# A selective scan on eight cores: two of sixteen states get their input from a matmul by a diagonal instead of from scaled and turned rows

## The chip, the cores and the metric

The kernel runs on all 8 cores of one Trainium2 chip. Each core runs the same program on its own four of 32 sequences; nothing is exchanged between cores. The metric is the time on the device, in microseconds, of the slowest core. Profiles are of one execution, on its slowest core (core 7 here). Engines are named as in the profile: PE is TensorE's matmul, PEld its weight load, DVE VectorE, ACT ScalarE, POOL GpSimd, SP SyncE.

## The reference

The input u is [32, 1024, 512]. Every row of 512 is normalised to xn. Two branches start from xn and are added to u:

```
# state space branch, 16 states, rank 64
x_dbl = xn @ W_x.T                                # [.., 96]: delta_r 64, B 16, C 16
delta = softplus(delta_r @ W_dt.T + b_dt)         # [.., 512]
A     = -exp(log_A)                               # [512, 16]
h[l, d, n] = exp(delta[l, d] A[d, n]) h[l-1, d, n] + delta[l, d] B[l, n] xn[l, d]
y[l, d]    = sum over n of h[l, d, n] C[l, n]  +  xn[l, d] D[d]
# linear branch, fake fp8 with one scale for all of xn and one for the weight
z = fp8(xn) @ fp8(weight).T + bias
out = u + y + z
```

The scan over l is the recursion in h; everything else is elementwise or a matrix product.

## The kernel before

**Stages.** Up to about 250 us each core reads all of u, since the fp8 scale needs the largest value of all of xn, and prepares weights. Then comes the scan stage, which the change touches. A core's four sequences are cut in halves of 512 positions: 8 chunks, K = 0 to 7. An even chunk (q = 0) is the first half of a sequence, an odd one the second half, whose scans start from the state that GpSimd kept of the chunk before.

**Slots.** Within a chunk the loops run over state n (16) and block c of 128 channels (4): 64 slots, slot = 4 n + c. Each engine has its own program over these slots, in the same order, tied by semaphores; no scheduler moves anything. What stands at which slot besides the scan work is in hand-written tables (PE_AT, ACT_AT, DVE_AT, TAKE_AT, PROJECT_AT, FFN_AT, D_AT, POOL_AT). Per slot:

- ScalarE makes avals = exp(delta A) for state n, block c (`decay`, L545; for slots 17 to 23 two per slot, for 24 to 30 none), and bT for state n + 1, row block c: delta x, positions on the partitions, 512 channels in the free dimension, times the column of B of that state (`make_bT`, L539). At slots 3, 4, 8 and 9 it also copies the turned xn of the next chunk (xnT, L512), at 19 the projected rows (dbl, L516), at 24, 25, 29 and 30 the softplus that makes delta (L525) between two table loads.
- TensorE turns four 128x128 blocks of bT into one PSUM bank (BP, L1095): the input of one scan, channels on the partitions and 512 positions in the free dimension. BP has two banks, so the group of a slot waits for the scan two slots before it (scan_done), and at c = 0 for bT_ready. Then it turns the finished products of three states before (LAG = 3) onto the output's accumulators Y (`add_up`, L1053), for which it waits for GpSimd (prod_done), and then does what the tables put at this slot: projections of the next chunk at slots 10, 12, 14, 16 (L979), two-part matmuls for delta (L966), the linear branch (L1072), D (`add_D`, L1062: four calls with xnT as stationary and a diagonal of D as moving operand).
- VectorE scans: h = avals h + BP along 512 positions (L891). It also has, for the next chunk, power at slots 2, 3, 7, 8 (L775, from the turned xn, after ScalarE's copy) and step at 11, 13, 15, 17 (L787); take_Y, the last chunk's output, ahead of the scans of slots 9 to 12 (L793); and `times_x` at 36, 39, 42, 45 (L768), which writes the next chunk's delta x into duT.
- GpSimd multiplies two blocks of h by C at a time (L471), in even chunks after a small copy of the last column (L469), and rounds for the fp8 branch at states 7, 9, 11 and 13 (L450, L456).

bT and avals have three buffers, h five. ScalarE's bT of state n waits until TensorE has read the one three states before (b_ready); its avals wait for the scan 12 slots before.

Of the kernel before, what the change touches and what calls it, by code (L numbers as in the profile page):

```python
# [9 lines left out]
ACT = mybir.ActivationFunctionType  # L10
AX_X = mybir.AxisListType.X

P = 128
NC = 4
# [3 lines left out]
NS = 16  # L18
# [4 lines left out]
NBP = 2  # L23
NA = 3
NB = 3
NM = 2
EPS = 1e-5
FP8_MAX = 448.0
# [77 lines left out]
class MiscEvents:  # L106
# [6 lines left out]
    def total(self, kind, bank):  # L113

        return (len(self.names[kind]) + NM - 1 - bank) // NM

    def before(self, kind, K, name):

        index = self.names[kind].index(name)
        if index >= NM:  # L120
            return kind, K, self.names[kind][index - NM]
        if kind == "pro":
            return None
        bank = index % NM
        earlier = ("pro", 0) if kind == "first" else ("first", 0) if K == 1 else ("mid", K - 1)
        return (*earlier, [n for i, n in enumerate(self.names[earlier[0]]) if i % NM == bank][-1])

    def at(self, kind, K, name):

        index = self.names[kind].index(name)  # L130
        bank = index % NM
        count = index // NM + 1
# [9 lines left out]
def build(nc, u, W_x, W_dt, b_dt, log_A, D_param, weight, bias, out):  # L142
# [16 lines left out]
    with ExitStack() as ctx:  # L159
        def sb(name, shape, dt=F32):  # L160
            return ctx.enter_context(nc.sbuf_tensor(name, shape, dt))

        def psum(name, shape, dt=F32):
            return ctx.enter_context(nc.psum_tensor(name, shape, dt))

        def sem(name):
            return ctx.enter_context(nc.semaphore(name))
# [7 lines left out]
        duT = sb("duT", [P, 2, NC, D])  # L175
        BT = sb("BT", [P, 2, NC, NS])
# [6 lines left out]

        bT = sb("bT", [P, NB, NC, D])
        avals = sb("avals", [P, NA, NC, L])
# [5 lines left out]
        ident = sb("ident", [P, P])  # L191
# [68 lines left out]
        BP = [psum(f"BP{j}", [P, L]) for j in range(NBP)]  # L260
# [52 lines left out]
        bT_ready = sem("bT_ready")  # L313
        a_ready = sem("a_ready")
        b_ready = sem("b_ready")
# [24 lines left out]
        def wait(eng, s, value):  # L340

            if value > 0:
                eng.wait_ge(s, value)
# [8 lines left out]
        def events(kind, slot):  # L352

            return [name for name in now(PE_AT, slot) if name in BODY[kind]]
# [128 lines left out]
        def _(act):  # L483
            a = nc.scalar
# [44 lines left out]
            def make_bT(Q, q, n, i):  # L529

                s = Q * NS + n
                if i == 0:
                    wait(act, b_ready, (s - NB + 1) * NC)
                    if n == 0:
                        act.wait_ge(BT_ready, Q + 1)
                        act.wait_ge(BT_scaled, 1)
                if n == 0:
                    act.wait_ge(duT_ready, NC * Q + i + 1)
                ins = a.activation(bT[:, s % NB, i], duT[:, q, i], ACT.Copy, scale=BT[:, q, i, n:n + 1])  # L539
                if i == NC - 1:  # L540
                    ins.then_inc(bT_ready, 1)

# [84 lines left out]
            for i in range(NC):  # L627
                make_bT(0, 0, 0, i)
# [30 lines left out]
        def _(dve):  # L659
# [13 lines left out]
            def take(kind, K, name):  # L673

                bank, count = misc.at(kind, K, name)
                dve.wait_ge(misc_ready[bank], count)
                return M[bank]
# [86 lines left out]
            def times_x(kind, K, Q, q, i):  # L764

                bank = take(kind, K, f"turn{i}")
                wait(dve, bT_ready, (Q - 1) * NS)
                v.tensor_tensor(duT[:, q, i], bank[:, :], xn[:, i], ALU.mult).then_inc(duT_ready, 1)  # L768

            def power(kind, K, Q, q, i):  # L770
# [145 lines left out]
        def _(pe):  # L916
            t = nc.tensor
# [24 lines left out]
            def event(kind, K, name, Q, q):  # L942

                what, i = parts(name)
                if what == "dbl" and kind != "pro":
                    return
                bank, ready = free(kind, K, name)
                if what == "xnT":
                    pe.wait_ge(xn_ready, Q + 1)
                    for j in range(NC):  # L950
                        last = t.transpose(bank[:, j * P:(j + 1) * P], xn[:, j, i * P:(i + 1) * P], ident[:, :])
                elif what == "dbl":
                    pe.wait_ge(Wx_ready, 1)
                    pe.wait_ge(xnT_ready, NC)
                    for c in range(NC):
                        last = t.matmul(bank[0:96, :], WxT[:, c], xnT[:, q, c], start=(c == 0), stop=(c == NC - 1))
                elif what == "BT":
                    pe.wait_ge(dbl_ready, Q + 1)
                    for j in range(NC):
                        last = t.transpose(bank[:, j * 96:(j + 1) * 96], dbl[0:96, j * P:(j + 1) * P], ident[0:96, 0:96])  # L960
                elif what == "pre":
                    if i == 0:
                        pe.wait_ge(dbl_ready, Q + 1)
                        pe.wait_ge(weights_turned, 2)
                        pe.wait_ge(bdt_loaded, 16)
                    last = t.matmul(bank[:, :], WdtT[:, i * P:(i + 1) * P], dbl[:, :], start=True, stop=True)  # L966
                elif what == "turn":
                    pe.wait_ge(delta_ready, NC * Q + NC)
                    for c in range(NC):
                        last = t.transpose(bank[:, c * P:(c + 1) * P], delta[:, q, c, i * P:(i + 1) * P], ident[:, :])  # L970
                last.then_inc(ready, 1)
# [85 lines left out]
            def add_D(K, q, i):  # L1057

                if K == 0:
                    pe.wait_ge(diagD_ready, NC)  # L1060
                for c in range(NC):
                    last = t.matmul(Y[i][:, c * P:(c + 1) * P], xnT[:, q, c, i * P:(i + 1) * P], diagD[:, c],  # L1062
                                    start=False, stop=False, skip_group_check=True)
                last.then_inc(D_added, 1)

            def add_ffn(K, q, i, half):

                pe.wait_ge(wq_ready, 1)
                pe.wait_ge(xq_ready, 2 * K + 2)
                pe.wait_ge(bias_ready, 1)  # L1070
                for c in (2 * half, 2 * half + 1):
                    t.matmul(Y[i][:, :], xq[:, q, c, i * P:(i + 1) * P], wq[:, c], start=False, stop=False,  # L1072
                             skip_group_check=True)
                if half == 1:
                    t.matmul(Y[i][:, :], one_r[:, 0:1].to_broadcast([2, P]), bias_r, start=False, stop=False,
                             skip_group_check=True).then_inc(ffn_added, 1)

            def add_up(K, n, i):

                if i == 0:  # L1080
                    pe.wait_ge(prod_done, 2 * (K * NS + n + 1))
                if n == 0:
                    wait(pe, y_taken, (K - 1) * NC + i + 1)
                turn_onto(i, h[:, (K * NS + n) % NH], n == 0).then_inc(sum_done, 1)

            def body(kind, K, q):
                for n in range(NS):
                    for c in range(NC):
                        unit = K * (NS * NC) + n * NC + c
                        buffer = (K * NS + n) % NB  # L1090
                        if c == 0:
                            pe.wait_ge(bT_ready, K * NS + n + 1)
                        wait(pe, scan_done, unit - NBP + 1)
                        for j in range(NC):
                            last = t.transpose(BP[unit % NBP][:, j * P:(j + 1) * P],  # L1095
                                               bT[:, buffer, j, c * P:(c + 1) * P], ident[:, :])
                        last.then_inc(b_ready, 1)
                        slot = n * NC + c
                        if n >= LAG:
                            add_up(K, n - LAG, c)  # L1100
                        elif kind != "first":
                            add_up(K - 1, n - LAG + NS, c)
                        if slot in D_AT:
                            add_D(K, q, D_AT.index(slot))
                        if slot in FFN_AT:
                            add_ffn(K, q, *divmod(FFN_AT.index(slot), 2))
                        for name in events(kind, slot):
                            event(kind, K, name, K + 1, 1 - q)
                        if kind != "last" and slot in PROJECT_AT:
                            projection(kind, K, K + 1, 1 - q, PROJECT_AT.index(slot))  # L1110

            for_chunks(pe, body)

            for n in range(NS - LAG, NS):
# [32 lines left out]
```

## Time and profile before

| | us |
|---|---|
| three runs, median (lowest to highest) | 983.04 (980.35 to 983.2) |
| the profiled execution: its own time | 980.03 |
| the profiled execution: span of its slowest core, 7 | 978.2 |
| spans of the other cores | 970.9 to 976.2 |

| busy on core 7 | us | share of the span |
|---|---|---|
| PE | 842.6 | 86% |
| PEld | 713.5 | 73% |
| DVE | 901.9 | 92% |
| ACT | 908.1 | 93% |
| POOL | 698.0 | 71% |

A busy time is the union of an engine's spans. Neighbouring instructions of ScalarE and VectorE overlap in their records, so the spacing of two starts is shorter than one instruction's duration. The ends of matmuls are modelled. The span leaves out some 2 us around the program, which the execution's own time holds.

### The profile page before, as it was taken

What the parts mean: (1) busy time and instruction counts of PE and PEld (TensorE: products, weight loads), DVE (VectorE), ACT (ScalarE), POOL (GpSimd) and SP (SyncE); (2) the same over time, 40 slices, a digit from 0 to 9 for tenths busy, and PEclk for the clock granted to TensorE, in tenths of its full rate; (3) what the DMA queues carried; (4) which work ended last, traced back from release to release, by engine and by line L of the source; (5) the groups of instructions that cost most, each with busy time, mean ns of one, the idle gap of its engine ahead of it and who ended that gap; (6) DMA issues with size and microseconds to landing.
All of it is one profiled execution on the core that took longest, in us unless ns stands there. A gap on an engine that the chain in (4) does not pass through costs nothing. (4 is left out here: it accounts for less than half of the span.)

```text
span 978.2 us, 17421 instructions; the slowest of 8 cores (970.9 to 978.2 us)
## 1 busy us (share of the span) xinstructions
PE 842.6 (86%) x6236; PEld 713.5 (73%) x6236; DVE 901.9 (92%) x942; ACT 908.1 (93%) x1720; POOL 698.0 (71%) x428
## 2 busy tenths in 40 slices
PE   3889988883489988997998899899979988997997
PEld 2778777773368876886787688768857876886786
DVE  2999999999899979999899999999999999998997
ACT  1889999999979998999999999999999999999992
POOL 0003000000489999999999999999999999999997
PEclk8886999997579989999999999999999999998999
DMA  8996899992002113311321231123114212111311
GB/s 243 323 339 228 288 323 339 344 335 85 11 33 89 44 44 98 99 44 51 101 79 44 81 105 46 53 93 93 45 45 126 65 48 88 54 41 48 98 58 61
DMA packets 40730, 118.13 MB, mean 121 GB/s; under 512 B 5091, under 2 KB 5091, under 8 KB 33478
## 3 DMA queue, kind: packets, MB, share of 16 engines
q1 hardware_dynamic: 40646, 117.04, 37.0%
q8 instruction: 50, 0.82, 0.3%
q14 instruction: 34, 0.28, 0.1%
HBM read 108.37 MB, written 8.65 MB: 120 GB/s over the span
## 5 line engine op out<-in xcount | busy, mean ns | idle before, releaser
L471 POOL TENSOR_TENSOR h<-h,crep 128x1024 f32<-128x1024 f32 x256 | 603.2, 2373 | 19.4 <-DVE h L891 8.9
L1095 PE MATMUL BP<-ident,bT 128*128 128x128 f32 x2048 | 327.7, 284 | 58.2 <-DVE h L891 42.4
L539 ACT ACTIVATE bT<-duT,BT 128x512 f32<-128x512 f32 x512 | 360.6, 713 | 8.4 <-PE BP L1095 7.6
L545 ACT ACTIVATE avals<-delta,Aneg 128x512 f32<-128x512 f32 x512 | 358.4, 713 | 0.1
L1095 PEld LDWEIGHTS BP<-ident,bT 128*128 128x128 f32 x2048 | 235.2, 144 | 152.6 <-DVE h L891 79.5
L891 DVE TENSOR_TENSOR_SCAN h<-avals,state,BP 128x512 f32<-128x512 f32 x256 | 309.9, 1262 | 18.2 <-PE BP L1095 14.1
L1053 PE MATMUL Y<-ident,h 128*128 128x128 f32 x2048 | 310.4, 276 | 10.5 <-POOL h L471 10.5
L891 DVE TENSOR_TENSOR_SCAN h<-avals,BP 128x512 f32<-128x512 f32 x256 | 296.8, 1205 | 22.6 <-PE BP L1095 20.7
L1053 PEld LDWEIGHTS Y<-ident,h 128*128 128x128 f32 x2048 | 242.5, 142 | 12.5 <-POOL h L471 12.4
L469 POOL COPY state<-h 128x2 f32<-128x2 f32 x128 | 24.5, 192 | 173.8 <-DVE h L891 172.9
L1032 PEld LDWEIGHTS BP<-xt 128*128 128x128 f32 x426 | 57.4, 206 | 41.4 <-ACT xt L556 40.8
L1032 PE MATMUL BP<-xt 128*128 128x2 f32 x426 | 60.5, 261 | 27.4 <-ACT xt L556 26.6
L837 DVE TENSOR_REDUCE bT<-h 128x3 f32<-128x1536 f32 (+1 forms) x32 | 61.0, 1921 | 0.5 <-ACT h L570 0.5
L440 POOL TENSOR_TENSOR shift<-shift,wq 128x2048 f32<-128x2048 f32 x1 | 4.1, 4083 | 80.0 <-DVE wq L817 80.0
L1022 PE MATMUL Y<-ident,avals 128*128 128x128 f32 x344 | 47.8, 296 | 9.4 <-DMA avals<-in_L_attn_u 9.3
L1022 PE MATMUL Y<-ident,h 128*128 128x128 f32 x364 | 51.5, 299 | 2.1 <-DMA h<-in_L_attn_u 2.1
L1022 PEld LDWEIGHTS Y<-ident,avals 128*128 128x128 f32 x344 | 43.2, 157 | 9.9 <-DMA avals<-in_L_attn_u 9.9
L1022 PEld LDWEIGHTS Y<-ident,h 128*128 128x128 f32 x364 | 47.0, 160 | 2.5 <-DMA h<-in_L_attn_u 2.3
L556 ACT ACTIVATE xt<-Y 128x384 f32<-128x384 f32 (+1 forms) x64 | 32.5, 508 | 9.5 <-PE Y L1022 9.5
L1072 PE MATMUL Y<-wq,xq 128*128 128x512 bf16 x128 | 38.1, 379 | 0.0
L456 POOL TENSOR_TENSOR xq<-shift,xq 128x1024 bf16<-128x1024 f32 x16 | 34.5, 2154 | 0.0
L450 POOL TENSOR_TENSOR shift<-xnT,xq 128x1024 f32<-128x1024 f32 x16 | 34.2, 2136 | 0.0
(167 smaller groups left out, 891.1 us busy)
## 6 DMA issues: line engine op xcount, KB each, us to landing
crep<-c_rows SPq DMA_DIRECT2D x128, 256.0 KB, 3.1
h<-in_L_attn_u SPq DMA_DIRECT2D x27, 1024.0 KB, 9.2
avals<-in_L_attn_u SPq DMA_DIRECT2D x26, 1024.0 KB, 9.6
duT<-in_L_attn_u SPq DMA_DIRECT2D x9, 1024.0 KB, 9.7
xt<-in_L_attn_u SPq DMA_DIRECT2D x8, 1024.0 KB, 7.3
out<-xt SPq DMA_DIRECT2D x7, 1024.0 KB, 5.8
delta<-in_L_ffn_weight SPq DMA_DIRECT2D x1, 1024.0 KB
out<-xt SPq DMA_DIRECT2D x4, 256.0 KB, 2.1
```

What stands on the lines that cost most here:

```text
L450: g.tensor_tensor(shift[:, cs], xnT[:, q, cs], xq[:, q, cs], ALU.add).then_inc(shifted, 1)
L456: g.tensor_tensor(xq[:, q, cs], shift[:, cs], xq[:, q, cs], ALU.subtract).then_inc(xq_ready, 1)
L471: g.tensor_tensor(hn, hn, crep[:, step % NCREP].unsqueeze(1).to_broadcast([P, NC // 2, L]), ALU.mult).then_inc(prod_done, 1)
L539: ins = a.activation(bT[:, s % NB, i], duT[:, q, i], ACT.Copy, scale=BT[:, q, i, n:n + 1])
L545: a.activation(avals[:, (K * NS + n) % NA, c], delta[:, q, c], ACT.Exp, scale=Aneg[:, c, n:n + 1]).then_inc(a_ready, 1)
L837: v.tensor_reduce(top_square[:, SC[b]:SC[b + 1]], squares(b)[:, 0:scalars[b]], AX_X, ALU.max).then_inc(squares_used, 1)
L891: v.tensor_tensor_scan(h[:, (K * NS + n) % NH, c], avals[:, (K * NS + n) % NA, c], BP[unit % NBP][:, :], initial, ALU.mult, ALU.add).then_ ...
L1022: last = t.matmul(Y[b % NC][:, k * P:(k + 1) * P], landing(b)[:, tile, c * P:(c + 1) * P], ident[:, :], is_transpose=True, start=(k == 0 a ...
L1032: last = t.matmul(BP[b % 2][:, 2 * k:2 * k + 2], folds[b % 2][:, k * P:(k + 1) * P], minus_share, start=True, stop=True)
L1053: last = t.matmul(Y[i][:, c * P:(c + 1) * P], blocks[:, c, i * P:(i + 1) * P], ident[:, :], is_transpose=True, start=(first and c == 0), s ...
L1072: t.matmul(Y[i][:, :], xq[:, q, c, i * P:(i + 1) * P], wq[:, c], start=False, stop=False, skip_group_check=True)
L1095: last = t.transpose(BP[unit % NBP][:, j * P:(j + 1) * P], bT[:, buffer, j, c * P:(c + 1) * P], ident[:, :])
```

## The change

For states 2 and 3 ScalarE no longer scales delta x (128 positions by 512 channels for each of four row blocks). It scales a 128x128 identity instead, so that bT holds a diagonal of B for each row block, in the first 128 of its 512 columns. TensorE then forms the same BP by a matmul: delta x as the stationary operand, which is turned by being stationary, and the diagonal as the moving one. The other 14 states are as before. TensorE now reads duT itself, so `times_x`, which writes the other half of duT, waits for TensorE's groups (b_ready) of the chunk before in place of ScalarE's bT (bT_ready).

```diff
+BY_DIAGONAL = (2, 3)
...
                 if n == 0:
                     act.wait_ge(duT_ready, NC * Q + i + 1)
-                ins = a.activation(bT[:, s % NB, i], duT[:, q, i], ACT.Copy, scale=BT[:, q, i, n:n + 1])
+                if n in BY_DIAGONAL:
+                    ins = a.activation(bT[:, s % NB, i, 0:P], ident[:, :], ACT.Copy, scale=BT[:, q, i, n:n + 1])
+                else:
+                    ins = a.activation(bT[:, s % NB, i], duT[:, q, i], ACT.Copy, scale=BT[:, q, i, n:n + 1])
...
                 bank = take(kind, K, f"turn{i}")
-                wait(dve, bT_ready, (Q - 1) * NS)
+                wait(dve, b_ready, (Q - 1) * NS * NC)
                 v.tensor_tensor(duT[:, q, i], bank[:, :], xn[:, i], ALU.mult).then_inc(duT_ready, 1)
...
                         for j in range(NC):
-                            last = t.transpose(BP[unit % NBP][:, j * P:(j + 1) * P],
-                                               bT[:, buffer, j, c * P:(c + 1) * P], ident[:, :])
+                            if n in BY_DIAGONAL:
+                                last = t.matmul(BP[unit % NBP][:, j * P:(j + 1) * P],
+                                                duT[:, q, j, c * P:(c + 1) * P], bT[:, buffer, j, 0:P],
+                                                start=True, stop=True)
+                            else:
+                                last = t.transpose(BP[unit % NBP][:, j * P:(j + 1) * P],
+                                                   bT[:, buffer, j, c * P:(c + 1) * P], ident[:, :])
                         last.then_inc(b_ready, 1)
```

## Rows read from the trace of the kernel before

**Rows 1.** Windows: busy us of PE, PEld, DVE, ACT, POOL; granted clock
```profile
619.17:707.27 88.10, 80.71 (x617) 67.15 (x615) 83.04 (x86) 88.05 (x144) 84.71 (x63) 1.00 0.22 70
707.27:796.60 89.33, 82.02 (x620) 67.22 (x618) 85.99 (x84) 89.02 (x146) 87.11 (x43) 1.00 0.25 75
...
251.50:277.00 25.50, 14.71 (x63) 11.46 (x64) 23.16 (x22) 18.94 (x32) 15.39 (x12) 0.57 0.06 21
```

**Rows 2.** Chain of waits, chunk 6: start, us, engine, tile, line
```profile
818.09 1.23 ACT avals L545 x2
```

**Rows 3.** Waits of chunks 1 to 6: total us, times, longest
```profile
ACT dbl L516 <- PE M L979: 3.3, 2, 2.4
```

**Rows 4.** Timeline of ScalarE, chunks 3 and 4: start, us, [idle before]
```profile
556.88 0.60 ACT L516 ACTIVATE dbl<-M 96x512 f32<-96x512 f32 x1 [0.82 <-PE M L979]
...
645.94 0.59 ACT L516 ACTIVATE dbl<-M 96x512 f32<-96x512 f32 x1
...
660.93 0.59 ACT L525 ACTIVATE delta<-M 128x512 f32<-128x512 f32 x1
```

**Rows 5.** Timeline of TensorE, chunk 4, slots 14 to 27
```profile
640.52 0.66 PE L1095 MATMUL BP<-ident,bT 128*128 128x128 f32 x4 [1.26 <-DVE h L891]
...
642.31 0.60 PE L1095 MATMUL BP<-ident,bT 128*128 128x128 f32 x4
...
644.34 1.02 PE L979 MATMUL M<-xnT,WxT 128*96 128x512 f32 x2
...
650.86 0.60 PE L1095 MATMUL BP<-ident,bT 128*128 128x128 f32 x4
...
659.43 1.02 PE L966 MATMUL M<-dbl,WdtT 128*128 128x512 f32 x2
```

**Rows 6.** Timeline of VectorE, chunk 4, slots 2 to 21
```profile
623.28 0.69 DVE L775 TENSOR_SCALAR xq<-M 128x512 uint16<-128x512 uint16 x1 [0.58 <-ACT xnT L512]
...
630.37 0.69 DVE L775 TENSOR_SCALAR xq<-M 128x512 uint16<-128x512 uint16 x1 [0.22 <-ACT xnT L512]
...
642.08 2.32 DVE L891 TENSOR_TENSOR_SCAN h<-avals,BP 128x512 f32<-128x512 f32 x2
...
651.57 1.22 DVE L891 TENSOR_TENSOR_SCAN h<-avals,BP 128x512 f32<-128x512 f32 x1 [0.39 <-PE BP L1095]
```

**Rows 7.** ScalarE's groups by line and shape: busy us, mean ns
```profile
L556 ACT ACTIVATE xt<-Y 128x384 f32<-128x384 f32 x43 | 20.4, 474 | 9.5 <-PE Y L1022 9.5
...
L556 ACT ACTIVATE xt<-Y 128x512 f32<-128x512 f32 x21 | 12.1, 578 | 0.0
```

**Rows 8.** Timeline of TensorE, chunk 2: one add_D, which issues four calls
```profile
498.58 1.06 PE L1062 MATMUL Y<-diagD,xnT 128*128 128x128 f32 x8
```

**Rows 9.** Timeline of TensorE, chunk 3: slots 15 and 16
```profile
553.67 0.60 PE L1095 MATMUL BP<-ident,bT 128*128 128x128 f32 x4
...
554.92 0.63 PE L1095 MATMUL BP<-ident,bT 128*128 128x128 f32 x4 [0.22 <-DVE h L891]
```

**Rows 10.** Timelines of TensorE, VectorE and GpSimd in chunk 0
```profile
273.48 1.11 PE L1095 MATMUL BP<-ident,bT 128*128 128x128 f32 x4 [0.59 <-DVE h L891]
...
277.26 1.22 DVE L891 TENSOR_TENSOR_SCAN h<-avals,BP 128x512 f32<-128x512 f32 x1 [1.02 <-PE BP L1095]
...
278.99 0.19 POOL L469 COPY state<-h 128x2 f32<-128x2 f32 x1
...
343.78 1.07 PE L1053 MATMUL Y<-ident,h 128*128 128x128 f32 x4 [2.00 <-POOL h L471]
```

**Rows 11.** Timelines of GpSimd, TensorE and VectorE in chunks 4, 5, 7
```profile
652.92 0.18 POOL L469 COPY state<-h 128x2 f32<-128x2 f32 x1 [0.15 <-DVE h L891]
...
713.31 0.66 PE L1053 MATMUL Y<-ident,h 128*128 128x128 f32 x4 [1.35 <-POOL h L471]
...
714.25 4.78 DVE L891 TENSOR_TENSOR_SCAN h<-avals,state,BP 128x512 f32<-128x512 f32 x4
...
890.84 1.12 PE L1053 MATMUL Y<-ident,h 128*128 128x128 f32 x4 [2.80 <-POOL h L471]
```

## Prediction

> **What bounds the kernel now.** I first cut the scan stage into its eight chunks (windows of the engines; a chunk ends where the scan's form changes between "avals,BP" and "avals,state,BP"). ScalarE is busy for 88.05 of the 88.10 us of chunk 4 and for 89.02 of 89.33 in chunk 5; VectorE for 83.04 and 85.99, GpSimd for 84.71 and 87.11 [rows 1]. In the chain of waits ScalarE's long instructions start 0.615 us apart [rows 2], so two for each of 64 slots, 79 us, fill most of a chunk. That looks like a bound in which every microsecond taken from ScalarE comes off the kernel.
>
> An average over a chunk can't say that, so I looked where ScalarE is tied to the others. In the list of waits one place inside the loop stops ScalarE most: the copy of dbl (L516), which stands in its order at slot 19 and needs TensorE's projection (L979), whose last part stands at TensorE's slot 16. Chunks 1 to 6 show 3.3 us there [rows 3]. In chunk 3 ScalarE waits 0.82 us at that copy [rows 4]. In chunk 4 it arrives at 645.94, while the projection that began at 644.34 ended at 645.36 [rows 4, 5]: a margin of 0.58 us, or 0.54 after the 0.04 that a hand-over takes. So ScalarE may run ahead up to slot 19 and no further.
>
> What sets the projection? From slot 8 to 17 VectorE also has its power, take_Y and step instructions and goes from one to the next without a gap; TensorE waits for VectorE, 1.26 us of it ahead of slot 14 [rows 5, 6]. That stretch starts when ScalarE delivers xnT at its slots 3 and 8, for which VectorE waits 0.58 and 0.22 us in chunk 4 [rows 6]. The ring is thus: ScalarE from slot 19 to slot 3 of the next chunk, VectorE and TensorE from slot 2 to 16, ScalarE again. bT of states 2 and 3 is made at ScalarE's slots 4 to 11: in the part of the ring that VectorE times, not ScalarE.
>
> **The change, part by part.**
> *ScalarE's scalings.* 64 instructions of 128x512 become 128x128. None of that shape is in the trace. 128 columns more cost 0.104 us (474 against 578 ns [rows 7]), so 384 fewer save 0.31 us, 2.5 us per chunk. Bounds: nothing, if the small form has a floor, and the whole spacing of 0.61. I take 0.31, from the slope. The forecast hangs little on it: what is saved ahead of the copy of dbl becomes a wait at that copy. Only the 0.22 us (the second wait for xnT, which follows four or more shorter scalings and needs 0.06 from each) and the margin of 0.54 can be gained, in even chunks.
>
> *TensorE's groups.* A transposing group of four (0.60 us with its last matmul's 0.273) steps in 0.109 us per instruction and takes 0.437. The operands of the change (f32 data stationary, an f32 diagonal moving, 128x128) stand in L1062: its four calls are recorded as eight matmuls in 1.06 us [rows 8], less 0.275 for the last, a step of 0.112. A group becomes 0.89 us: 0.45 more for 8 slots in each of 8 chunks, 29 us of TensorE. The price is that of a row of the same shape, so its bounds are close.
> A rule speaks against this more strongly. The Trainium skill, TensorE: Matmul & The Clock Gate, section Terms, calls the transposing mode 4 times faster for FP32; by it a group would take 1.75 us and the sum would be that of the last rival. L1062 shows a factor of two.
>
> *Where 0.45 us is hidden, and where not.* TensorE's idle time hides it at slots 8 to 14 of an ordinary chunk: the 1.26 us ahead of slot 14 take up whatever came before [rows 5]. Slot 14 has a projection behind it and no idle time follows. Slot 15's group begins at 642.31; it will begin 0.45 later and take 0.45 more, so its last matmul ends at 642.91+0.90. A scan starts 0.11 us after that (as from 650.86+0.60 to 651.57 [rows 5, 6]): at 643.92. Now it starts at 642.08+1.13=643.21 [rows 6]. VectorE loses 0.71 us. Slot 15 holds TensorE for 642.76+0.89+0.44, slot 16 for 0.87, so the last projection starts at 644.96 instead of 644.34, 0.62 later.
>
> *Even chunks (2, 4).* VectorE: -0.22+0.71=+0.49. The copy of dbl: data at 645.36-0.22+0.62, copy 0.04 later, 645.80, 0.14 earlier than now; ScalarE, 2.5 us ahead, waits there. Its next tie is the last softplus: the matmuls of 659.43 end at 660.45, ScalarE takes them at 660.93, a margin of 0.44 [rows 4, 5], and they come 0.49 later. ScalarE ends 0.05 late. Two such chunks: 0.1.
>
> *Odd chunks (1, 3, 5).* TensorE's slot 15 begins at 553.67, slot 16 at 554.92 after 0.22 idle; now slot 16 begins at 553.67+0.45+0.89+0.44=555.45, 0.53 later [rows 9]. ScalarE already waits for this copy, so it is late by 0.5 down to slot 3 of the next chunk, where VectorE waits for it. Three chunks: 1.5.
>
> *First chunk.* TensorE's granted clock is 0.57 up to 277 us [rows 1], the lower level (1.2 GHz) for most of it; there a group takes twice 0.437 and would take twice 0.89. VectorE already waits 1.02 us for slot 11 [rows 10]. Slots 10 and 11 add 0.85 or more each: scan 11 comes 1.7 late. GpSimd starts on that half at 278.99, 0.5 us after the scan's end at 277.26+1.22 [rows 10], so it is 1.2 late. It ends the chunk: TensorE waits 2.00 us for it at 343.78 [rows 10]. I take 1.2. Bounds: 0.6 if the clock rises a group earlier; 2.4 if all four groups at the lower level (3.5) come through, less the 0.59 idle ahead of slot 10 [rows 10] and GpSimd's 0.5.
>
> *Chunks 6 and 7.* In even chunks GpSimd waits for VectorE a last time near state 5 (0.15 at 652.92) and then works on end; TensorE waits for its products 1.35 us in chunk 5 and 2.80 in chunk 7 [rows 11]. GpSimd is late with VectorE, by 0.49, not by ScalarE's 0.05. In chunk 5 that is covered: the scan of slot 5 starts near 714.25+1.17, and its group at 713.31+0.49 has 0.9 us to spare, with no idle row on VectorE [rows 11]. Chunk 7 has no such cover: +0.44. It has no projections, but at slots 8, 14 and 15 the scan alone stands beside a group, with about 0.25 us to spare for 0.45: +0.6.
>
> *Moved wait.* times_x now waits for b_ready in place of bT_ready, for a count that VectorE's own scans passed more than 30 slots earlier: no cost. No DMA is added, removed or moved.
>
> **Sum** against the profiled execution's 980.03: 1.2+1.5+0.1+0.44+0.6 = +3.8 us, 983.9. The median of the three runs is 983.04; the four executions lie from 980.03 to 983.2, their middle near 981.7. From there I forecast 985.5, +0.39%. A measurement of this kernel tells about 0.3%, 2.9 us, from no change, so this stands just outside.
>
> **Rivals.**
> 1. *Faster: ScalarE's 2.5 us reach the end.* For it: ScalarE is full [rows 1]. Against it: the wait at the copy of dbl [rows 3, 4]. It decides if that copy waits no longer than now. GpSimd would cap it: 171.82 us busy in the 177.43 of chunks 4 and 5 [rows 1] and some 0.08 for each of 32 hand-overs (278.99+0.19 to its multiply) leave 3 us per pair of chunks, 9 in all: 972. With the margins alone and no cost on TensorE, 3x0.76=2.3 less: 979.4.
> 2. *No change.* VectorE has 5.1 and 3.3 us without work per chunk [rows 1]; if a delay of slot 15 falls into waits that are not on the ring, and the first chunk's clock rises earlier, 0 to +2.9 is left: 983.
> 3. *Clock.* After the wait of 2.00 us a group of four takes 1.07 instead of 0.60 [rows 10]. Longer waits for GpSimd in chunks 3 and 5 (1.35 becomes 1.8) may bring the lower level there too, near 1 us each: +6 to +9, 989.
> 4. *Four instruction times per call.* 1.31 us more per group, 10.5 per chunk. TensorE's idle time in all of chunk 4 is 88.10-80.71=7.4 [rows 1]; if some 4 of it lie where they help, 6 us for 7 chunks: 1024. It needs L1095 to cost twice what L1062 does. This is what the rule of the Trainium skill (TensorE: Matmul & The Clock Gate, Terms) would make here.
>
> **Numbers.** Forecast 0.40 (1.5 to 6 us more, of which 0.08 lies under 2.9), no change 0.32, faster 0.14, clock 0.12, fourfold 0.02. Faster by over 0.3%: 0.14; within: 0.40; slower: 0.46. Range: from somewhat below the margins' gain (977) to the upper bounds of the first chunk and the clock case (992); this leaves out the capped gain and the fourfold case. The likeliest case's own range is 983 to 988.
>
> **What would show it.** Shortened scalings near 0.4 us each; 256 more recorded matmuls on BP; ScalarE's wait at the copy of dbl, about 0.5 us or less in chunks 3 to 6, growing to 2 or 3 in each; VectorE waiting about 0.7 us at slot 15; odd chunks 0.5 longer, even chunks the same. Wrong if the wait at that copy stays small and chunks become 1 to 2 us shorter, or if the groups of states 2 and 3 are not near 0.89 us.

## The result and the profile after

The changed kernel took 984.02 us (median of 20 runs), the kernel before 980.55 us (20 runs on the same chips): ratio 1.0034 with a 95% interval of 1.0023 to 1.0045, some 3.3 us slower. The forecast was 985.5 us from a base of 981.7, or +3.8 us. All ratios leave out the executions in which the cores of one die ran over 1% longer at a lower clock, so they can differ a little from the quotient of the medians. The profiled execution of the changed kernel took 982.61 us, with a span of 980.8 us on its slowest core, 3.

What the change does to each engine is seen first in the groups by line and shape, ScalarE and then TensorE (busy us, mean ns of one).

```profile
L543 ACT ACTIVATE bT<-duT,BT 128x512 f32<-128x512 f32 x448 | 315.2, 712 | 12.6 <-PE BP L1100 7.5 <-PE BP L1104 4.4 <-issue 0.5
...
L541 ACT ACTIVATE bT<-ident,BT 128x128 f32<-128x128 f32 x64 | 25.3, 398 | 0.0
```

```profile
L1104 PE MATMUL BP<-ident,bT 128*128 128x128 f32 x1792 | 282.7, 281 | 26.0 <-DVE h L895 12.1 <-ACT bT L543 7.9
...
L1100 PE MATMUL BP<-bT,duT 128*128 128x128 f32 x512 | 72.3, 287 | 12.3 <-DVE h L895 12.1
```

A shortened scaling takes 398 ns in place of 712, 0.314 us less; the slope of [rows 7] had given 0.31. The Trainium skill (ScalarE: Activation LUTs, What ACT_TABLE_LOAD costs) gives 280 ns + 0.833 ns per element for an instruction with one per-partition operand, by estimate 387 and 707 ns. The trace agrees within 3%. The 256 calls of states 2 and 3 on TensorE are recorded as 512 matmuls, two for each, as in [rows 8].

The waits of chunks 1 to 6 (total us, times, longest) tell where ScalarE's saving went; [rows 3] is the row of before.

```profile
ACT dbl L517 <- PE M L983: 16.2, 6, 3.6
...
PE Y L1057 <- POOL h L472: 6.8, 4, 2.3
...
DVE h L895 <- PE BP L1100: 3.7, 6, 0.7
```

ScalarE waits at the copy of dbl in each of the six chunks, 16.2 us against 3.3. Beside it stands a wait that before didn't have: VectorE at slot 15 for TensorE's longer group, once in each chunk. The second row, TensorE's waits for GpSimd's products, matters further down. Such a place, where one engine's order makes it wait for another, is called a tie below. ScalarE's timeline of chunks 3 and 4 (start, us, idle before) answers to [rows 4].

```profile
558.40 0.60 ACT L517 ACTIVATE dbl<-M 96x512 f32<-96x512 f32 x1 [2.86 <-PE M L983]
...
573.98 0.60 ACT L526 ACTIVATE delta<-M 128x512 f32<-128x512 f32 x1 [0.48 <-PE M L970]
```

```profile
647.39 0.59 ACT L517 ACTIVATE dbl<-M 96x512 f32<-96x512 f32 x1 [2.27 <-PE M L983]
...
661.77 0.72 ACT L543 ACTIVATE bT<-duT,BT 128x512 f32<-128x512 f32 x1
662.60 0.60 ACT L526 ACTIVATE delta<-M 128x512 f32<-128x512 f32 x1
```

TensorE's slots 14 to 16 of chunk 4 answer to [rows 5], VectorE's slots 2 to 21 to [rows 6].

```profile
643.27 1.02 PE L983 MATMUL M<-xnT,WxT 128*96 128x512 f32 x2
644.13 1.05 PE L1100 MATMUL BP<-bT,duT 128*128 128x128 f32 x8
645.02 0.60 PE L1057 MATMUL Y<-ident,h 128*128 128x128 f32 x4
645.46 0.60 PE L1104 MATMUL BP<-ident,bT 128*128 128x128 f32 x4
...
646.33 1.02 PE L983 MATMUL M<-xnT,WxT 128*96 128x512 f32 x2
```

```profile
624.93 0.69 DVE L779 TENSOR_SCALAR xq<-M 128x512 uint16<-128x512 uint16 x1 [0.58 <-ACT xnT L513]
...
631.72 0.66 DVE L779 TENSOR_SCALAR xq<-M 128x512 uint16<-128x512 uint16 x1
...
645.29 1.22 DVE L895 TENSOR_TENSOR_SCAN h<-avals,BP 128x512 f32<-128x512 f32 x1 [0.68 <-PE BP L1100]
```

A group of the change holds TensorE for 645.02-644.13=0.89 us; VectorE's second wait for xnT (0.22) is gone and the wait at slot 15 is 0.68 (0.56 in odd chunks).

**Time by chunk.** The time from the first scan of a chunk to that of the next (of chunk 7: to the end), median of the eight cores, in us. Chunks 0 and 1 stand together, since a microsecond moves between them from core to core.

| | 0 and 1 | 2 | 3 | 4 | 5 | 6 | 7 |
|---|---|---|---|---|---|---|---|
| before | 187.3 | 88.20 | 89.45 | 88.09 | 89.34 | 86.73 | 93.86 |
| after | 189.6 | 88.23 | 90.08 | 88.11 | 89.97 | 87.18 | 94.52 |
| scale_only | 187.3 | 87.44 | 89.43 | 87.34 | 90.67 | 86.40 | 94.52 |
| matmul_only | 189.6 | 88.56 | 90.12 | 88.45 | 91.39 | 87.51 | 94.61 |
| state2 | 189.0 | 87.43 | 90.15 | 87.34 | 90.71 | 86.39 | 95.39 |
| state3 | 189.6 | 88.24 | 90.08 | 88.12 | 89.97 | 87.20 | 94.29 |
| proj13 | 188.9 | 87.66 | 90.89 | 87.55 | 89.29 | 86.62 | 94.93 |
| not_first | 189.5 | 88.23 | 90.07 | 88.11 | 90.71 | 87.18 | 93.64 |
| early_before | 189.3 | 86.33 | 91.24 | 86.18 | 91.06 | 86.28 | 93.45 |
| early_after | 190.8 | 86.60 | 91.25 | 86.46 | 91.06 | 86.57 | 93.83 |
| late_back | 184.3 | 88.19 | 89.45 | 88.08 | 89.35 | 86.73 | 93.21 |
| late_back_after | 186.4 | 88.22 | 90.08 | 88.12 | 89.97 | 87.18 | 93.63 |
| late_back_early | 184.8 | 86.29 | 89.65 | 87.05 | 90.01 | 86.84 | 93.54 |
| late_back_early_after | 186.0 | 86.57 | 89.10 | 86.46 | 89.00 | 86.57 | 93.41 |

The even chunks 2 and 4 are unchanged, the odd ones 0.63 longer, chunk 6 by 0.45, chunk 7 by 0.66. The first two together are 2.3 longer, only in part by the path that was forecast. Before, five of eight cores have 187.3 there and three 188.9; after, three have 188.3 to 188.7 and five 189.6. The upper value comes with a lower clock in chunk 1. TensorE of core 3 after its wait for GpSimd, and the granted clock (the number ahead of the DMA share) of that stretch:

```profile
357.54 0.66 PE L1057 MATMUL Y<-ident,h 128*128 128x128 f32 x4 [2.25 <-POOL h L472]
358.04 0.95 PE L1104 MATMUL BP<-ident,bT 128*128 128x128 f32 x4
358.78 1.06 PE L1057 MATMUL Y<-ident,h 128*128 128x128 f32 x4
```

```profile
350.00:356.00 6.00, 4.78 (x40) 4.33 (x40) 5.00 (x5) 6.00 (x13) 5.84 (x6) 1.00 0.12 44
356.00:365.00 9.00, 7.46 (x53) 7.46 (x54) 6.59 (x8) 6.54 (x15) 8.84 (x7) 0.81 0.26 36
```

Groups of four take 1.06 us where they took 0.60, the lower level of 1.2 GHz for part of that stretch. The three cores of after that escape this in chunk 1 have it in chunk 3 or 5 (91.5 us instead of 90.0), and core 2 has it in chunks 1 and 5. Before, core 7 has it in chunk 1 and again in chunk 3, cores 0 and 1 once, the other five in none of chunks 1, 3 and 5. The end of chunk 0 differs too: before, all eight cores have a stretch at the lower clock there (0.72 granted in 341 to 347 us on core 2), after, only the three that escape it in chunk 1. That is what moves time between chunks 0 and 1. Each kernel's chunk times are of one execution, so how many cores are hit is known from that one alone.

### The profile page after: what moved, and what is told of

Read it like the earlier page. It is cut to its first block, busy times and chain, and to the rows that moved or that the text cites. A ratio compares the mean times of both kernels' runs of the same rounds, so it can differ in the third digit from the quotient of the medians.

```text
span 980.8 us, 17933 instructions; the slowest of 8 cores (976.4 to 980.8 us)
## 1 busy us (share of the span) xinstructions
PE 874.8 (89%) x6492; PEld 753.1 (77%) x6492; DVE 902.2 (92%) x942; ACT 889.2 (91%) x1720; POOL 697.9 (71%) x428
## 4 chain that ended last, share of the span: by engine, by line
PE 33%; DVE 24%; ACT 22%; POOL 13%; issue 6%; SPq 1%; DMA 1%; POOLq 0%; DVEq 0%; ACTq 0%
POOL h L472 10%; ACT avals L549 9%; PE BP L1104 9%; ACT bT L543 8%; PE Y L1057 8%; DVE h L895 7%; DVE bT L841 7%; PE BP L1100 4%; PE M L970 3%; PE Y L1026 2%; DVE bT L834 2%; DVE bT L836 2%; DVE bT L835 2%; PE Y L1076 1%; POOL xq L457 1%
## 5 line engine op out<-in xcount | busy, mean ns | idle before, releaser
L543 ACT ACTIVATE bT<-duT,BT 128x512 f32<-128x512 f32 x448 | 315.2, 712 | 12.6 <-PE BP L1100 7.5
L1104 PE MATMUL BP<-ident,bT 128*128 128x128 f32 x1792 | 282.7, 281 | 26.0 <-DVE h L895 12.1
L1104 PEld LDWEIGHTS BP<-ident,bT 128*128 128x128 f32 x1792 | 203.6, 142 | 96.3 <-DVE h L895 46.4
L1036 PEld LDWEIGHTS BP<-xt 128*128 128x128 f32 x426 | 62.8, 223 | 33.7 <-ACT xt L560 30.4
L1100 PEld LDWEIGHTS BP<-bT,duT 128*128 128x128 f32 x512 | 65.0, 196 | 30.2 <-DVE h L895 12.4
L1036 PE MATMUL BP<-xt 128*128 128x2 f32 x426 | 65.3, 272 | 20.3 <-ACT xt L560 20.1
L1100 PE MATMUL BP<-bT,duT 128*128 128x128 f32 x512 | 72.3, 287 | 12.3 <-DVE h L895 12.1
L1026 PE MATMUL Y<-ident,avals 128*128 128x128 f32 x344 | 53.4, 319 | 9.4 <-DMA avals<-in_L_attn_u 9.4
L1026 PEld LDWEIGHTS Y<-ident,avals 128*128 128x128 f32 x344 | 48.9, 170 | 9.5 <-DMA avals<-in_L_attn_u 9.5
```

The costliest lines, as they stand in the source:

```text
L1026: last = t.matmul(Y[b % NC][:, k * P:(k + 1) * P], landing(b)[:, tile, c * P:(c + 1) * P], ident[:, :], is_transpose=True, start=(k == 0 a ...
L1036: last = t.matmul(BP[b % 2][:, 2 * k:2 * k + 2], folds[b % 2][:, k * P:(k + 1) * P], minus_share, start=True, stop=True)
L1100: last = t.matmul(BP[unit % NBP][:, j * P:(j + 1) * P], duT[:, q, j, c * P:(c + 1) * P], bT[:, buffer, j, 0:P], start=True, stop=True)
L1104: last = t.transpose(BP[unit % NBP][:, j * P:(j + 1) * P], bT[:, buffer, j, c * P:(c + 1) * P], ident[:, :])
```

## The experiments

All were timed in five rounds against the kernel before on the same chip. Line numbers are those of each kernel.

### The two halves of the change

**scale_only**: ScalarE's part without TensorE's. The kernel leaves out the scan inputs of states 2 and 3 for three blocks of four.

```diff
-                ins = a.activation(bT[:, s % NB, i], duT[:, q, i], ACT.Copy, ...)
+                if n in (2, 3):
+                    ins = a.activation(bT[:, s % NB, i, 0:P], duT[:, q, i, 0:P], ACT.Copy, ...)
...
+                            block = 0 if n in (2, 3) else c
```

> Edit: ScalarE's scalings of states 2 and 3 are shortened to 128 columns, TensorE goes on turning rows (of the first block of channels for all four blocks, so the scan inputs of states 2 and 3 are left out for three blocks of four). This is the change's saving without its price. Ring theory: the saving stops at the copy of dbl; gained are at most 0.22 + 0.54 us in chunks 2, 4 and 6 and nothing in odd chunks: ratio 0.997 to 1.000 (0 to -2.5 us), ScalarE waiting 2 to 3 us more per chunk at that copy, slot 15 without a wait. Rival (ScalarE is the bound, 2.5 us per chunk reach the end, GpSimd caps at 1.5 per chunk): ratio 0.988 to 0.991, no new wait at that copy.

Measured: 979.92 us, ratio 1.0003 (0.9991 to 1.0014). Chunks 2 and 4 gain 0.76 and 0.75, which is the 0.22 of [rows 6] and the margin of 0.54 worked out from [rows 4, 5]; chunk 6 gains 0.33. Odd chunks gain nothing where no clock falls, and ScalarE waits (waits of 345 to 883 us):

```profile
ACT dbl L516 <- PE M L982: 14.0, 6, 3.1
```

So ScalarE's 2.5 us per chunk are worth nothing beyond the margins even where TensorE pays no price: rival 1 falls, the ring stands. But the 1.5 us of chunks 2 and 4 don't reach the end either. Chunk 7 is 0.66 longer in the median, and in chunks 3 and 5 some cores lose 1.4 to 1.5 us to the clock. Two cores of this run have nearly the same wait for GpSimd in chunk 3 and part ways behind it; first core 0, then core 1:

```profile
534.40 0.66 PE L1056 MATMUL Y<-ident,h 128*128 128x128 f32 x4 [1.79 <-POOL h L471]
534.89 0.96 PE L1099 MATMUL BP<-ident,bT 128*128 128x128 f32 x4
535.64 1.06 PE L1056 MATMUL Y<-ident,h 128*128 128x128 f32 x4
```

```profile
531.57 0.66 PE L1056 MATMUL Y<-ident,h 128*128 128x128 f32 x4 [1.66 <-POOL h L471]
532.06 0.60 PE L1099 MATMUL BP<-ident,bT 128*128 128x128 f32 x4
532.49 0.60 PE L1056 MATMUL Y<-ident,h 128*128 128x128 f32 x4
```

**matmul_only**: TensorE's price without ScalarE's saving; the rows of states 2 and 3 are scaled as before and turned by a plain matmul with the identity.

```diff
+                            if n in (2, 3):
+                                last = t.matmul(BP[unit % NBP][:, j * P:(j + 1) * P],
+                                                bT[:, buffer, j, c * P:(c + 1) * P], ident[:, :],
+                                                start=True, stop=True)
```

> Edit: ScalarE as before (128x512 for all states); TensorE forms states 2 and 3 by a plain matmul of the scaled rows with the identity instead of by transposes. This is the change's price without its saving. Ring theory: odd chunks +0.5 to 0.6 as with the change; even chunks +0.1 to 0.7, since without ScalarE's lead the copy of dbl can be neither 0.14 earlier nor the 0.22 us wait go away: ratio 1.003 to 1.006. VectorE waits about 0.6 to 0.7 us at slot 15. Rival (the saving is worth something that the price hides): the ratio lies above the change's 1.0034 by the 0.5 to 1% that the saving is worth, 1.009 or more.

Measured: 984.74 us, 1.0056 (1.0038 to 1.0073). VectorE waits 0.68 and 0.56 us at slot 15, as with the change. Chunks 2 and 4 lose 0.36, chunk 6 0.78, odd ones 0.67 where no clock falls (90.12 against 89.45 in chunk 3). The loss of the change is thus TensorE's. ScalarE's saving pays it back in chunks 2 and 4 (88.56 against 88.23) and 0.33 of it in chunk 6, and nothing in the odd ones.

### One state at a time

**state2** and **state3**: the change for one state only.

```diff
-BY_DIAGONAL = (2, 3)
+BY_DIAGONAL = (2,)
```

> Edit: only state 2 goes by the diagonal (slots 8 to 11). Ring theory: all four groups lie ahead of TensorE's idle time before slots 11, 12 and 14, so no wait at slot 15; ScalarE's 1.25 us ahead of the copy of dbl give 0.2 to 0.7 us in chunks 2, 4, 6: ratio 0.997 to 1.001. Rival (the price is spread evenly over the longer groups, half of them remain): ratio 1.0017.

> Edit: only state 3 goes by the diagonal (slots 12 to 15). Ring theory: slots 14 and 15 are both in it, so VectorE waits 0.6 to 0.7 us at slot 15 as with both states; of the saving only the margin of the copy of dbl is left: odd chunks +0.6, even chunks 0 to +0.3: ratio 1.002 to 1.005, as with both states. Rival (spread evenly): ratio 1.0017, the same as with state 2 alone.

Measured: state 2 alone 980.41 us, 1.0010 (0.9995 to 1.0025); state 3 alone 982.94 us, 1.0031 (1.0016 to 1.0046). State 3 has the chunks of the whole change to 0.02 us from chunk 2 to 6. State 2, at slots 8 to 11, has no wait at slot 15; its even chunks are those of scale_only (-0.77, -0.75 and -0.34), and its odd chunks without a fall of the clock are as before (89.4 in chunk 3 on four cores, 89.3 in chunk 5 on two). So the 0.45 us of a group are hidden at slots 8 to 11, and the price stands at state 3's slots 12 to 15; the forecast had named 14 and 15.

### The projection out of the way

**proj13**: the changed kernel with the third projection one slot earlier, so that none stands behind slot 14's longer group.

```diff
-PROJECT_AT = [10, 12, 14, 16]
+PROJECT_AT = [10, 12, 13, 16]
```

> Edit: the changed kernel with the third projection at slot 13 instead of slot 14, so that slot 14 holds a long group but no projection. Ring theory: the group of slot 15 starts about 0.9 us earlier, the wait of VectorE at slot 15 falls from 0.68 and 0.56 us to 0.2 or less, and the 0.6 us per odd chunk go: ratio 1.0005 to 1.002. Rival (the 29 us more on TensorE cost the same wherever the projection stands): ratio 1.0034 as before the edit.

Measured: 981.03 us, 1.0006 (0.9992 to 1.0020). The wait at slot 15 falls from 0.68 and 0.56 us to 0.11 and 0. Even chunks fall by 0.56 to 0.57 against the changed kernel, odd ones to 89.4 (chunk 3, cores with the full clock) and 89.29. One slot in a table takes the price of the ring away; that shows its place: slot 14's long group with a projection behind it, ahead of slot 15's. The whole is no faster than the kernel before: in its profiled execution chunks 0 and 1 are 1.6 us longer, five cores lose clock in chunk 3 (90.9), and chunk 7 is 1.07 us longer.

### The first chunk

**not_first**: the changed kernel with chunk 0 as before.

```diff
-                if n in BY_DIAGONAL:
+                if n in BY_DIAGONAL and Q > 0:
...
-                            if n in BY_DIAGONAL:
+                            if n in BY_DIAGONAL and K > 0:
```

> Edit: the changed kernel, but chunk 0 scales and turns rows for all states, so no long group runs where TensorE has its lower clock. The forecast's first term (chunk 0 costs 1.2 us through GpSimd): chunks 0 and 1 together fall back from 189.6 us to 187.3 plus 0.6: ratio 1.0015 to 1.0025. Rival (chunk 0's long groups are hidden, and the 2.3 us of chunks 0 and 1 come from a clock that falls in chunk 1 instead of chunk 0): the sum stays near 189 us, ratio 1.003 to 1.004.

Measured: 982.87 us, 1.0025 (1.0002 to 1.0047). The ratio's interval holds both expectations; the chunk times decide. Chunks 0 and 1 take 189.5, as with the change in chunk 0, so most of the 2.3 us there is not the long groups of chunk 0. The three cores without a fall of the clock in chunk 1 give the parts: 187.3 before, 187.9 here (0.6, the odd chunk 1), 188.3 to 188.7 with the whole change. On those cores the long groups of chunk 0 thus cost 0.4 to 0.8, and not the forecast's 1.2. On the five cores with a fall in chunk 1 they cost nothing: 189.5 to 189.7 here, 189.6 with the whole change. Before, such cores have 188.9, again 0.6 to 0.7 less; the rest of the 2.3 is that five cores have the fall and not three.

### The ring earlier

**early_after** and **early_before**: TensorE's four projections one to three slots earlier and its last two matmuls for delta two slots earlier, in the changed kernel and in the one before. ScalarE's copy of dbl stays at its slot 19.

```diff
-PROJECT_AT = [10, 12, 14, 16]
+PROJECT_AT = [9, 10, 11, 13]
...
-PE_AT = {..., "dbl": 10, "pre0": 19, "pre1": 20, "pre2": 26, "pre3": 27,
+PE_AT = {..., "dbl": 9, "pre0": 19, "pre1": 20, "pre2": 24, "pre3": 25,
```

> Edit: the changed kernel with its projections at slots 9, 10, 11, 13 and the last two matmuls for delta at 24, 25, so that ScalarE's ties at slot 19 and 30 come some 4 and 2 us earlier. Ring theory: ScalarE's wait at the copy of dbl goes from 2.3 to 2.9 us per chunk to 0, slot 15 has no wait, even chunks become at least 0.8 us shorter; then GpSimd's products are the next tie and take part of it back in the odd chunks: ratio 0.995 to 0.999. Rival (the copy of dbl was not what held ScalarE's saving): ratio 1.001 to 1.0034.

> Edit: the kernel before with the same earlier slots for the projections and the last two matmuls for delta; no diagonal. Ring theory: ScalarE waits at the copy of dbl by at most 0.8 us per odd chunk and has a margin in even ones, so the move alone gives little: ratio 0.998 to 1.000, and less than the changed kernel gains by it. Rival (the move is good by itself and the diagonal still costs its 0.34%): ratio lower than that of the changed kernel with the move.

Measured: early_after 982.74 us, 1.0028 (1.0013 to 1.0043); early_before 980.38 us, 1.0008 (0.9989 to 1.0026). The first was expected to be faster than the kernel before and wasn't, and early_before is not slower than it, as its rival expectation had it (0.2% apart, with intervals that overlap). The ring did open: no wait at the copy of dbl is left, and chunks 2 and 4 are 1.6 us shorter in early_after and 1.9 in early_before. Chunks 3 and 5 give it back, 1.7 to 1.8 us in both. In early_after chunks 0 and 1 are 3.5 us longer as well: all eight cores lose clock in chunk 1, where TensorE waits 2.25 us for GpSimd. What stands in the odd chunks now is that wait for GpSimd, early_after's chunk 3:

```profile
540.83 0.66 PE L1057 MATMUL Y<-ident,h 128*128 128x128 f32 x4 [2.25 <-POOL h L472]
```

In chunk 5 of before it was 1.35 [rows 11], in early_after's 2.27. GpSimd works on end in even chunks (some 84 of 88 us, and a hand-over of 0.08 at each of 32 copies), so a shorter even chunk only makes TensorE wait longer for it in the odd one. In early_before there is a second reason: ScalarE, which is spared nothing there, is busy for 177.26 of the 177.58 us of chunks 2 and 3 (core 1), so the move can only shift time from one chunk to the next. In early_after it is busy for 172.93 of 177.86 (core 4), so there GpSimd is the reason, which the next experiment bears out.

### GpSimd out of the way

Four kernels move the second half of the rounding for an odd chunk (round_back, two instructions of 2.1 us) from the even chunk ahead of it into the odd chunk itself, whose GpSimd has no copies of the last column: **late_back** (kernel before), **late_back_after** (changed kernel), **late_back_early** and **late_back_early_after** (the same two with the tables of the last experiment).

```diff
+BACK_AT = [1, 2]
...
+                    if q == 1 and n in BACK_AT:
+                        round_back(K, 1, BACK_AT.index(n))
...
-                        stages[stage](K + 1, 1 - q, half)
+                        if q == 1 or stage == "round_up":
+                            stages[stage](K + 1, 1 - q, half)
```

> The kernel before, with one move on GpSimd: the two subtractions of the rounding for an odd chunk (round_back) stand in the odd chunk itself, after its states 1 and 2, and no longer in the even chunk ahead of it. An even chunk's work on GpSimd falls by two instructions of about 2.3 us, an odd chunk's grows by as much. Theory A (GpSimd's products are the tie at which even chunks end): TensorE's waits for GpSimd in the first states of chunks 3, 5 and 7 (1.35 us in chunk 5, 2.80 in chunk 7) shrink below 0.5; chunk 7 becomes 1.5 to 2.8 us shorter, chunks 1, 3 and 5 between 0 and 1.3 us each; ratio 0.994 to 0.998. Theory B (these waits lie beside another bound, ScalarE's row of instructions): the waits go, the chunks stay within 0.2 us; ratio 0.999 to 1.001.

> The changed kernel with the same move on GpSimd. Theory A: the price of the diagonal in the last two steps (chunk 6 by 0.45, chunk 7 by 0.66) goes with the waits for GpSimd, as do the stretches at half clock; what the ring through slot 15 costs (0.6 in odd chunks) stays: 2 to 4 us under the changed kernel, ratio to the kernel before 0.996 to 1.000. Theory B: as the changed kernel, 1.002 to 1.004.

> The kernel before with the move on GpSimd and with the earlier projections (slots 9, 10, 11, 13; dbl at 9; the delta matmuls of the last two blocks two slots earlier). Theory A (ring first, GpSimd next): even chunks keep the 1.9 us that the earlier projections gave them, and odd chunks, with no wait for GpSimd, stay at 88 to 89 in place of 91.1; 6 to 9 us in all, ratio 0.991 to 0.994. Theory B (odd chunks give it back at another tie): 0.998 to 1.001.

> The changed kernel with both moves. With no tie at slot 15 and none at GpSimd, the 2.5 us per chunk that ScalarE is spared can reach the end, and TensorE's 0.45 us per group lies in its idle time. Theory A: at or below the kernel before with both moves, 0.988 to 0.994 of the kernel before. Rival (TensorE's longer groups hold back VectorE at other slots too): 1 to 4 us above the kernel before with both moves, 0.993 to 0.998. Theory B: 1.000 to 1.003.

| | median us | ratio to before (980.05) | interval |
|---|---|---|---|
| late_back | 975.41 | 0.9954 | 0.9926 to 0.9981 |
| late_back_after | 979.70 | 0.9998 | 0.9982 to 1.0014 |
| late_back_early | 973.61 | 0.9934 | 0.9912 to 0.9957 |
| late_back_early_after | 973.74 | 0.9930 | 0.9907 to 0.9953 |

The waits of 345 to 883 us, of late_back first and then of late_back_early_after:

```profile
ACT dbl L520 <- PE M L983: 0.9, 1, 0.9
...
PE Y L1057 <- POOL h L472: 0.6, 2, 0.4
```

```profile
DVE h L899 <- PE BP L1108: 21.2, 38, 1.8
...
ACT delta L530 <- PE M L974: 7.3, 12, 0.7
```

GpSimd's tie is shown: TensorE's waits for it fall from 4.6 us to 0.6 in late_back, and the last kernel has none of these and none at the copy of dbl; what ScalarE waits for there is the matmuls for delta, 7.3 us in 12 waits, and VectorE waits 21.2 us for TensorE's groups. But the places were not all as expected. In late_back the gain is in chunks 0 and 1 (3.0 us) and 7 (0.65, expected 1.5 to 2.8), and chunks 2 to 6 stay, which fits a ring through ScalarE that is still closed there.

The pair late_back and late_back_after is the change with GpSimd's cover taken away: 975.41 to 979.70, 4.3 us. Chunks 3 and 5 cost 0.63 and chunk 6 0.45, exactly as with GpSimd's wait; that the 0.45 would go with it was expected and did not happen. Chunk 0 now shows what the long groups cost there when GpSimd does not cover them: 94.97 becomes 96.48 us.

With both ties gone no cost of the change is left to see (0.9934 and 0.9930, each known to 0.2%): chunk 1 and chunks 3 to 7 are 0.1 to 1.1 us shorter with it, chunk 2 is 0.3 longer and chunk 0 2.3 (94.70 to 96.99). Here ScalarE's saving is worth something at last: in late_back_early ScalarE waits 0.5 us in all of 345 to 883 us (core 2), so it is the bound, and chunks 1 to 6 together become 3.2 us shorter, of the 15 us that ScalarE is spared in them. Both kernels are some 6.5 us faster than the kernel before, and so faster by more than the changed kernel. By those chunk times the last one with chunk 0 left as before would be 2 us better still; that is an estimate, and was not tried.

## Why the prediction was right, and which steps failed

1. *Scalings and groups.* 0.31 us saved per scaling, 0.89 us per group: measured 0.314 and 0.89. The rule that speaks against the change (the Trainium skill, TensorE: Matmul & The Clock Gate, Terms: the transposing mode 4 times faster for FP32) would by estimate have made a group 1.75 us. The trace shows twice 0.437, so a factor of two for this form.
2. *The ring.* That ScalarE's saving ends in a wait at the copy of dbl held: 2.27 us in even and 2.86 in odd chunks. VectorE lost 0.68 at slot 15 (forecast 0.71). Even chunks +0.03 and +0.02 (forecast 0.05). state2, state3 and proj13 show the place: slots 14 and 15, with the projection between them. times_x, whose wait was moved, has no idle time ahead of it in either kernel (32 times each).
3. *Odd chunks: the step failed, 0.5 against 0.63.* "ScalarE already waits for this copy, so it is late by 0.5" rests on chunk 3 of core 7 [rows 4], in which that core loses clock (90.48 us instead of 89.45). In chunk 3 of the other cores, and in chunk 5 of all, ScalarE doesn't wait at the copy of dbl (in chunk 1 it does, 2.0 us or more); it waits at the last softplus. Core 7, chunk 5, before:

```profile
734.53 0.59 ACT L516 ACTIVATE dbl<-M 96x512 f32<-96x512 f32 x1
...
749.88 0.60 ACT L525 ACTIVATE delta<-M 128x512 f32<-128x512 f32 x1 [0.26 <-PE M L966]
```

   The last projection comes 0.51 later, as forecast (0.53), and the copy 0.40 later (27.26 to 27.66 us after the chunk's first scan, median of the cores). What counts is VectorE: apart from slot 15 it has no wait from slot 4 to slot 20 that could make up for slot 15, so scan 16 starts 0.62 later (26.72 to 27.34 us, chunk 5 of core 0), and so does TensorE's last matmul for delta. The last softplus comes 0.62 later (42.61 to 43.23) and its wait grows from 0.26 to 0.48. From there ScalarE is as late as VectorE (at slot 51 VectorE waits 0.24 us for ScalarE's avals, before and after), and that is the chunk's loss. That the loss passes through the softplus is read from these times; no run moves the softplus alone.
4. *Chunk 6: right size, wrong path.* +0.45 against 0.44, but not "GpSimd is late with VectorE": late_back and late_back_after show the same 0.45 without a wait for GpSimd. It is VectorE's own loss. The halves add up in this chunk (scale_only -0.33, matmul_only +0.78), and from scan 16 to its end every scan is 0.45 to 0.47 late. In chunk 4 VectorE is as late, and a wait for ScalarE's avals at slot 59 takes that up (0.54 before, 0.12 after); chunk 6 has no such wait. Chunk 4 before:

```profile
700.87 1.22 DVE L891 TENSOR_TENSOR_SCAN h<-avals,BP 128x512 f32<-128x512 f32 x1 [0.54 <-ACT avals L545]
```

5. *Chunk 7: the loss is there, its way to the end is not.* VectorE loses 0.84 us at slots 8, 14 and 15 (from scan 7 to scan 16 it takes 13.17 us before and 14.01 after, on cores at the full clock there), where 0.6 was forecast. The chunk's +0.66 mixes that with the clock: the two cores of after that keep the full clock take 93.69 and 93.75, against 93.20 to 93.39 on the three of before that lose it only at the very end. In late_back and late_back_after VectorE loses 0.83 too, yet the cores with the full clock up to the last 2 us end nearly alike (93.12 to 93.40 and 93.17 to 93.33); the 0.42 between their medians is the clock of four cores.
6. *First chunk: the step failed.* "Scan 11 comes 1.7 late", and GpSimd 1.2. Scan 10 did come 0.84 late (23.51 and 24.35 us after the first, medians), though 0.68 of it stood already at scan 8, but scan 11 came only 0.40 late (25.70 and 26.10): the stretch at the lower clock ended 23.0 to 25.3 us after the first scan, before at 24.3 to 27.9, so slot 11's group came after its end on most cores. The path through GpSimd holds where there is a delay to see. On cores 0, 6 and 7 the first half of GpSimd's product of the last state ends at 107.57, 107.49 and 107.91 us after the first scan, against 107.15 to 107.23 before, and these are the cores on which the long groups cost 0.4 to 0.8. On the other five it ends at 107.14 to 107.18, no later than before, and there they cost nothing. In place of the 1.2 stand these 0 to 0.8 and, on five cores instead of three, a fall of the clock in chunk 1; the odd chunk 1 adds its 0.6 as forecast for its kind.
7. *Rival 3 (clock) came in part.* GpSimd's wait in chunk 3 grew to 1.85 (forecast 1.8), but only two of eight cores lost clock in chunk 3 and two in chunk 5, at 1.5 us rather than 1; it adds to the forecast case and does not replace it. Five cores lose clock in chunk 1, of which this rival did not speak.

That the sum came out (+3.8 against +3.3, interval 2.3 to 4.4) is in part luck. The ring through slot 15 was right in its place and near in size. The first chunk's term was too large (1.2 against 0 to 0.8), that of the three odd chunks too small (1.5 against 1.9), the terms of chunks 6 and 7 were near in size by other ways than those named, and falls of the clock, which the sum left out, moved on and off some cores.

## What to carry to other kernels

Time that is taken from a busy engine was worth only the smallest margin at its next tie here; work such margins out from the starts of the instructions, on a core and in a chunk where the clock doesn't fall, and then look for the tie behind them, since three stood in a row: the projection, the last softplus and GpSimd's products. A cost is best tried at the slot where it stands next to a tie: one number in a table (a projection one slot earlier) took back nearly all that the change had cost (1.0034 to 1.0006). Where an engine works on end in one half of a loop's period and has room in the other, move its work across before shortening anything else.

## What the runs showed of the hardware

- A wait of TensorE of 1.4 to 2.3 us is followed on some cores by the lower clock (0.81 granted in 356 to 365 us of the changed kernel, groups of 1.06 us for 0.60), on others not: waits for GpSimd of 1.79 us with it and 1.66 without in scale_only's chunk 3, of 1.38 us with it (core 7) and 1.43 without (core 0) in that chunk of the kernel before, of 2.25 us with it in the changed kernel's chunk 1 and 2.25 without in early_after's chunk 3. It needn't be GpSimd: in late_back's chunk 3 core 7 falls behind a wait of 1.40 us for VectorE. What decides stays open. A fall costs one of chunks 3 and 5 1.0 to 1.7 us, and since the slowest core counts, the number of cores that escape it enters the time.
- late_back_after and late_back_early_after show no such fall in chunks 3 and 5 on any core of their profiled executions; late_back shows three.
